# Diffusion-transformer block on one core: scores on four quarters of TensorE, the first norm one step further ahead through two DMA passes, and a new order of the projections

## What was changed

The scores of both halves of a tile are issued together, with the head's column tile swapped in the second half, and go to banks 0 and 1 for tile 0 and, in the loop and the last step, to a third bank (the one that the transposed probabilities used) and bank 0 for tile 1. The first norm of step s+2 is made in step s: VectorE turns 32x32 blocks into `x_ln`, four DMAs write `features` in DRAM and four read it back into `h1`, which is scaled in place at the start of the next step. TensorE no longer transposes those rows in the loop. In the loop, tile 0 scores follow the first values unit, the output projections run whole, each right behind its place, and the last three q/k projections follow both.

```diff
-UNITS = ["v0", "v1", "ln2t", "v2", "v3", "ln1t", "ff1_0", "ff1_1", "ff1_2", "ff1_3", "qk0", "qk1", "qk2", "qk3",
-         "qk4", "qk5", "qk6", "ff2_0", "ff2_1", "o0", "qk7", "o1"]
+UNITS = ["v0", "ln2t", "v1", "v2", "v3", "ff1_0", "ff1_1", "ff1_2", "ff1_3", "qk0", "qk1", "qk2", "qk3", "qk4",
+         "ff2_0", "ff2_1", "o0", "o1", "qk5", "qk6", "qk7"]
...
+def score_bank(t, half, this):
+
+    return half if t == 0 or isinstance(this.before, int) else (2, 0)[half]
...
+def column_tile(h, half):
+
+    return h if half == 0 else 1 - h
...
+            def sort_features(turned_before, sent):
+
+
+                sp.wait_ge(turned1_made, turned_before)
+                for g in range(P // BLOCK):
+                    sp.dma_start(features[:, :, g, :, :].rearrange("f k t q -> k f (t q)"),
+                                 turned1[g * BLOCK:(g + 1) * BLOCK, :, :, :].rearrange("k f t q -> k f (t q)")).then_inc(features_in, 16)
+                sp.wait_ge(features_in, sent)
+                by_chunk = features.rearrange("(c j) k g t q -> c (j k) g t q", c=DC)
+                for c in range(DC):
+                    for t in range(TILES):
+                        sp.dma_start(h1[:, c, t * P:(t + 1) * P].rearrange("p (g q) -> p g q", q=BLOCK),
+                                     by_chunk[c, :, :, t, :]).then_inc(h1_in, 16)
...
                 for i in range(HP):
-                    pair = HP * half + i
                     for b in range(2):
                         tok = slice(t * P + b * SEQ, t * P + (b + 1) * SEQ)
-                        for h in range(2):
-                            rows = slice(DH * h, DH * (h + 1))
-                            last = pe_mm(s_ps[half][rows, i * P + b * SEQ:i * P + (b + 1) * SEQ],
-                                         qk[rows, pair, tok], qk[rows, PAIRS + pair, tok], True, True)
-                last.then_inc(s_done[2 * t + half], 1)
+                        for half in range(2):
+                            pair = HP * half + i
+                            for h in range(2):
+                                rows, at = slice(DH * h, DH * (h + 1)), DH * column_tile(h, half)
+                                last = pe_mm(s_ps[score_bank(t, half, this)][at:at + DH, i * P + b * SEQ:i * P + (b + 1) * SEQ],
+                                             qk[rows, pair, tok], qk[rows, PAIRS + pair, tok], True, True)
+                            if i == HP - 1 and b == 1:
+                                last.then_inc(s_done[2 * t + half], 1)
...
             def step(s):
                 prev, this, nxt = turns(pe, s)
                 sent = pe.snap(s * 64)
-                left_by_step(prev, this)
-                scores(0, 0, this)
-                scores(0, 1, this)
+                left_by_step(this)
                 values(0, this)
+                scores(0, this)
+                rows2_transposed(prev)
                 values(1, this)
-                rows2_transposed(prev)
-                scores(1, 0, this)
-                scores(1, 1, this)
+                scores(1, this)
                 values(2, this)
                 values(3, this)
-                rows1_transposed(nxt)
                 for u in range(4):
                     ff1(u, prev)
-                for u in range(7):
+                for u in range(5):
                     project_qk(u, nxt)
                 attend(0, this, sent)
                 ff2(0, prev)
                 ff2(1, prev)
-                project_out(0, this, pairs=range(0, HP))
+                project_out(0, this)
                 attend(1, this, sent)
-                project_out(0, this, pairs=range(HP, PAIRS))
-                project_qk(7, nxt)
                 project_out(1, this)
+                for u in range(5, 8):
+                    project_qk(u, nxt)
...
+            def scale1_in_place(d, arrived):
+                dve.wait_ge(h1_in, arrived)
+                hv = h1[:, :, :].rearrange("p c (b k) -> p c b k", b=NB)
+                nc.vector.tensor_tensor(hv, hv, mod_t[:, SC1, :, bass.ds(d * NB, NB)].unsqueeze(3).to_broadcast([P, DC, NB, SEQ]),
+                                        ALU.mult).then_inc(scaled1, 1)
+
+            def turn_rows1(far):
+                for t in range(TILES):
+                    dve.wait_ge(xn1_made[t], far.made)
+                apart(dve, dve_passed, far.made)
+                nc.vector.transpose(turned1.rearrange("p f t q -> p t f q"),
+                                    xn1.rearrange("p t (f k) -> p t f k", k=BLOCK)).then_inc(turned1_made, 1)
...
@@ DVE, end of first_step @@
+                far = far_turn(dve, 0)
                 ln2_stats(0, this)
                 ln2_rows(0, this)
                 project_biased(1, this)
+                ln1_stats(far, 48)
+                ln2_stats(1, this)
+                ln1_rows(far)
+                ln2_rows(1, this)
+                turn_rows1(far)
@@ DVE, step @@
+                scale1_in_place(dve.snap(s + 1), dve.snap(s * 64))
                 maxima(0, 0, this)
...
                 turn_probs(1, 0, this)
                 turn_probs(1, 1, this)
+                ln1_stats(far, loads)
+                dve.wait_ge(written[0], stores)
+                ln1_rows(far)
+                turn_rows1(far)
                 att_low(0, 0, this)
```

More of the change, by code:

```diff
@@ L28 @@
 SH1, SC1, SH2, SC2 = range(4)
-UNITS = ["v0", "v1", "ln2t", "v2", "v3", "ln1t", "ff1_0", "ff1_1", "ff1_2", "ff1_3", "qk0", "qk1", "qk2", "qk3",
-         "qk4", "qk5", "qk6", "ff2_0", "ff2_1", "o0", "qk7", "o1"]
+UNITS = ["v0", "ln2t", "v1", "v2", "v3", "ff1_0", "ff1_1", "ff1_2", "ff1_3", "qk0", "qk1", "qk2", "qk3", "qk4",
+         "ff2_0", "ff2_1", "o0", "o1", "qk5", "qk6", "qk7"]
 BANK = {unit: i % 3 for i, unit in enumerate(UNITS)}
+BANK["ln1t"] = 1
 END_BANK = {"ln2t": 1, "ff1_0": 2, "ff1_1": 0, "ff1_2": 1, "ff1_3": 2, "ff2_0": 0, "ff2_1": 1}
 LAST_BANK = {"o0": 1, "o1": 0, "ff2_0": 2, "ff2_1": 0}
+def score_bank(t, half, this):
+    return half if t == 0 or isinstance(this.before, int) else (2, 0)[half]
 def by_pe(this, n):
     return n if this.before == 0 else 4 + n
+def column_tile(h, half):
+    return h if half == 0 else 1 - h
 class Turn:
@@ L61, in turns, with far_turn @@
     return [Turn(counts[i + 1], counts[i]) for i in range(3)]
+def far_turn(engine, s):
+    return Turn(s + 3, s + 2) if isinstance(s, int) else Turn(engine.snap(s + 3), engine.snap(s + 2))
 def count_halves(engine, s, this):
@@ L155, in dit_block_kernel @@
         turned_rows = [nc.dram_tensor(f"turned_rows{t}", (P, P // BLOCK, PAIRS, BLOCK), F32, kind="Internal").ap() for t in range(TILES)]
+        turned1 = x_ln[:, :, :].rearrange("p t d -> p (t d)").rearrange("p (f t q) -> p f t q", t=TILES, q=BLOCK)
+        features = nc.dram_tensor("features", (DIM // BLOCK, BLOCK, P // BLOCK, TILES, BLOCK), F32, kind="Internal").ap()
         gate_rows = nc.dram_tensor("gate_rows", (BATCH, 2, DIM), F32, kind="Internal").ap()
@@ L160, in dit_block_kernel @@
         pt_ps = ctx.enter_context(nc.psum_tensor("probs_t_ps", [P, HALF], F32))
+        s_ps.append(pt_ps)
         av_ps = [ctx.enter_context(nc.psum_tensor(f"att{i}", [P, HALF], F32)) for i in range(2)]
@@ L165, in dit_block_kernel @@
         stage_in, small_in, w_hi_made, w_lo_made = sems("stage_in", 3), sems("small_in", 3), sem("w_hi_made"), sem("w_lo_made")
-        filled, ident_made, bias_made = sem("filled"), sem("ident_made"), sem("bias_made")
+        filled, ident_made = sem("filled"), sem("ident_made")
         c_exp_made, silu_step, c_t_done = sem("c_exp_made"), sem("silu_step"), sem("c_t_done")
@@ L174, in dit_block_kernel @@
         qk_done, ff1_done, ff2_done, o_done = sems("qk_done", 8), sems("ff1_done", 4), sems("ff2_done", 2), sems("o_done", 2)
+        turned1_made, features_in, h1_in = sem("turned1_made"), sem("features_in"), sem("h1_in")
         turned_made, written, moved = sem("turned_made"), sems("written", 2), sems("moved", 2)
@@ L224, in load_x @@
             def load_x(d, turn):
-                hold(sp, xn1_made[1], turn.before)
                 src = x_v[d] if isinstance(d, int) else x_v[bass.ds(d, 1), :, :, :].squeeze(0)
+                if isinstance(d, int):
+                    hold(sp, xn1_made[1], turn.before)
                 sp.dma_start(x_ln[:, :, :], src).then_inc(x_in, 16)
+            def sort_features(turned_before, sent):
[9 more added lines that the diff above has]
+                                     by_chunk[c, :, :, t, :]).then_inc(h1_in, 16)
             def load_res(d, turn):
@@ L251, in write_turned, with read_turned @@
                 sp.dma_start(turned_rows[t], turned[t]).then_inc(written[t], 16)
-            def read_turned(t, s, this):
-                sp.wait_ge(written[t], sp.snap(s * 16))
+            def read_turned(t, stores, this):
+                sp.wait_ge(written[t], stores)
                 sp.wait_ge(av_done[t], this.before)
@@ L295, in _ @@
                 load_small(i)
+            load_x(2, Turn(3, 2))
```

(103 more changed lines are left out.)

## The computation

```python
# x (64, 64, 256), c (64, 1, 256), HEADS, DH = 16, 64, INNER = 1024, MLP = 1024
mod = silu(c) @ W_mod + b_mod
sh_msa, sc_msa, g_msa, sh_mlp, sc_mlp, g_mlp = jnp.split(mod, 6, axis=-1)
x = x + g_msa * attention(layernorm(x) * (1 + sc_msa) + sh_msa, W_qkv, W_out, b_out)   # softmax, scale 1/8
x = x + g_mlp * ff(layernorm(x) * (1 + sc_mlp) + sh_mlp, W1, b1, W2, b2)               # exact gelu
```

## Baseline

| | before |
|---|---|
| median of 3 runs | 741.96 us |
| profiled execution | 740.17 us, span 738.4 us |
| TensorE (PE) busy | 701.5 us, 95% |
| VectorE (DVE) / ScalarE (ACT) / GpSimd (POOL) busy | 438.9 / 309.1 / 231.2 us |
| granted TensorE clock, mean | 1.00 |
| two steps of the loop, from the start of the scores | 45.26 and 44.40 us |
| TensorE busy in those two | 43.82 and 42.62 us |
| DMA share in those two | 0.24 and 0.23 |
| DMA packets | 50306, of them 7024 under 512 B |

### Profiler output for the unedited kernel

One profiled execution on the slowest core, in us unless ns is written; L12 is line 12 of the kernel. 1 busy time (PEld: TensorE's weight loads), 2 busy tenths in 40 slices (PEclk: granted clock), 3 DMA queues, 4 the chain that ended last, 5 costly groups with the idle time before them and its releaser, 6 DMA issues.

```text
span 738.4 us, 20421 instructions
## 1 busy us (share of the span) xinstructions
PE 701.5 (95%) x8518; PEld 657.2 (89%) x8518; DVE 438.9 (59%) x855; ACT 309.1 (42%) x537; POOL 231.2 (31%) x325
## 2 busy tenths in 40 slices
PE   6999999999999999999999999999999999999997
PEld 5888888998989899898998989899898999989996
DVE  5575828467392764928457392764928457393754
ACT  3564524335253452534335253452525335253442
POOL 1033325042341413325042341423325142341422
PEclk9999999999999999999999999999999999999999
DMA  8631040322203122041322213223031321303101
GB/s 278 167 102 31 29 129 29 114 71 79 77 28 123 62 101 83 28 128 28 114 71 71 86 28 114 71 94 89 30 125 32 114 71 62 95 28 114 59 2 44
DMA packets 50306, 59.07 MB, mean 80 GB/s; under 512 B 7024, under 2 KB 44848, under 8 KB 50288
## 3 DMA queue, kind: packets, MB, share of 16 engines
q1 hardware_dynamic: 50288, 58.81, 25.1%
HBM read 39.79 MB, written 19.01 MB: 80 GB/s over the span
## 4 chain that ended last, share of the span: by engine, by line
DVE 36%; PE 30%; DMA 12%; POOL 8%; issue 8%; SPq 3%; ACT 2%; DVEq 0%; POOLq 0%
PE dense L336 24%; DMA probs_t<-turned_rows 5%; DMA turned_rows<-xn 5%; PE att L336 5%; DVE row_sum L806 4%; DVE h_lo L854 4%; DVE row_max L795 4%; DVE g_hi L868 3%; DVE stats L811 3%; DVE probs L800 3%; POOL x L1140 3%; POOL o_buf L1138 3%; DVE xn L883 3%; SPq L258 2%; DVE att_lo L891 2%
## 5 line engine op out<-in xcount | busy, mean ns | idle before, releaser
L336 PE MATMUL dense<-h_hi,wqkv_hi 128*128 128x256 f32 x512 | 147.9, 289 | 14.7 <-DVE h_lo L854 13.6
L336 PE MATMUL dense<-h_lo,wqkv_hi 128*128 128x256 f32 x512 | 145.4, 284 | 0.0
L336 PE MATMUL dense<-h_hi,wqkv_lo 128*128 128x256 f32 x512 | 145.3, 284 | 0.0
L891 DVE TENSOR_TENSOR att_lo<-att,att_hi 128x512 fp32r<-128x512 f32 x64 | 41.4, 686 | 136.7 <-ACT att_hi L619 136.7
L619 ACT ACTIVATE qk<-dense 128x512 f32<-128x512 f32 x128 | 76.3, 597 | 99.8 <-PE dense L336 99.8
L336 PEld LDWEIGHTS dense<-h_hi,wqkv_hi 128*128 128x128 f32 x512 | 98.6, 193 | 18.3 <-issue 16.9
L1138 POOL TENSOR_TENSOR y_buf<-y_buf,gate 128x256 f32<-128x256 f32 x31 | 22.8, 737 | 257.5 <-DVE y_buf L896 257.5
L336 PEld LDWEIGHTS dense<-h_lo,wqkv_hi 128*128 128x128 f32 x512 | 98.8, 193 | 0.0
L336 PEld LDWEIGHTS dense<-h_hi,wqkv_lo 128*128 128x128 f32 x512 | 98.7, 193 | 0.0
L619 ACT ACTIVATE att_hi<-att 128x512 fp32r<-128x512 f32 x64 | 35.0, 596 | 124.3 <-PE att L336 124.3
L1124 POOL TENSOR_TENSOR probs<-probs,row_inv 128x512 f32<-128x512 f32 x64 | 68.5, 1090 | 58.0 <-DVE row_inv L808 58.0
(11 more groups left out here) (98 smaller groups left out, 1614.3 us busy)
## 6 DMA issues: line engine op xcount, KB each, us to landing
probs_t<-turned_rows SPq DMA_DIRECT2D x112, 128.0 KB, 2.8
gate<-gate_rows SPq DMA_DIRECT2D x64, 128.0 KB, 3.0
turned_rows<-xn SPq DMA_DIRECT2D x14, 512.0 KB, 2.6
turned_rows<-probs SPq DMA_DIRECT2D x14, 512.0 KB, 3.5
x_ln<-in_x_dram SPq DMA_DIRECT2D x16, 256.0 KB, 2.8
x_res<-in_x_dram SPq DMA_DIRECT2D x16, 256.0 KB, 2.7
out_dram<-y_buf SPq DMA_DIRECT2D x15, 256.0 KB, 2.2
gelu<-in_L_cond_W_dram SPq DMA_DIRECT2D x5, 256.0 KB, 2.6
```

The source lines that it names most:

```text
L336: return nc.tensor.matmul(ps, a, b, start=start, stop=stop)
L891: nc.vector.tensor_tensor(att_lo[:, t, :, cols], av_ps[b][:, :].rearrange("p (i q) -> p i q", i=PAIRS), att_hi[:, t, :, cols].bitcast(F32) ...
```

## A guess before measuring

TensorE was taken to bound the loop: 4.1 to 4.2 us saved less about 2.1 of new wait nets 2.0 a step, 28 us in 14 steps, plus about 2 at the edges, against a 9 us stall: 720 us, range 709 to 733.

## On the chip

The edit cost 1.3% of the run time.

The changed kernel takes 751.53 us (4 runs, 748.24 to 752.51) against 741.25 us (4 runs, 740.33 to 743.0) of the kernel before: a ratio of 1.0132, 95% interval 1.0098 to 1.0165. It is slower by 10 us, where 720 was forecast. That is 1.3%: clear of the spread of the runs, and less than the 2% from which a change is called slower here.

A forecast was written before the change was run, and what follows sets the result against it.

The forecast's parts named there:

- the bare wait: Behind the second attend, the second output projection waits for the chain through att_hi and att_lo: about 2.1 us a step.
- TensorE bounds the loop: In the loop, TensorE is busy some 43 of 45 us of each step, so its queue's losses or gains move the end.
- the scores would go from 2.08 to 1.16 us a tile: Scores spread over all four quarters of TensorE should cost the same as an attend, saving 0.92 us twice a step.
- The clock, put at nothing: TensorE was taken to run the loop at full clock; no loss of clock was priced.
- The saving of 4.1 to 4.2 us a step: Per loop step: faster scores, no transposes of the first norm, and no waits for h_lo and probs_t.
- The wait for the turned probabilities: TensorE's wait for probs_t, 0.56 us a step, should vanish because the turned probabilities have longer.
- The net of 2.0 us a step: Saving less the new wait in each loop step: 2.0 us, times 14 steps 28 us.
- The one stall in step 1: Rows for step 2, turned only at the first step's end, stall maxima and second scores once, some 9 us.
- The round trip, forecast at 11 us: Writing 1024 and reading 2048 packets at about 59 ns each per engine: near 11 us.
- The strongest way to the other side: Small packets arrive late every step, VectorE holds maxima back; 3 us a step brings 750 us or more; slower overall: 0.06.

## Afterwards

### Why the prediction was wrong

The main cause of the slowdown is the place of the second output projection. It follows the second attend with nothing between, so that TensorE idles 2.13 us at 15 places for the copy and the low part of the attention output (32.0 us), and the idle time brings TensorE's clock down to half in 8 of the 14 loop steps of the profiled run. With half an output projection and one q/k unit put back between the two, and all else of the change kept, the kernel took 705.97 us, against 751.53 with the change and 740.92 before. So all the rest of the change is a gain of 35 us, and this one order costs 45.6.

The forecast had the bare wait, and priced it rightly. It missed by 31 us (720 against 751.53) because of two other steps, each worth about half of that: it left TensorE at full clock, and it made the saving of a step too large by 1.1 us, which is 15 us in 14 steps.

Point by point:

- **That TensorE bounds the loop, and that the scores would go from 2.08 to 1.16 us a tile: right.** The block took 1.16 us, and 2.08 again with only the swap of the column tile undone. The Trainium skill, TensorEngine Tiling (Array Packing), section Overview, says that the array can be used as four independent 64x64 tiles, and the trace agrees.
- **The new wait, forecast at 2.1 us a step: right.** Behind the attend stand two copies, 1.08 us together, and two subtractions, 1.29 us together; they left 2.13 us idle.
- **The clock, put at nothing: the first step that failed.** The forecast said "at full clock" from the kernel before, and carried that over to a kernel with a bare wait of 2 us in each step. In the changed kernel the granted clock went from 1.00 to 0.50 (2.4 to 1.2 GHz) for about 3.4 us behind that wait, in 8 steps, and an output projection took 4.43 us instead of 2.94. With 16 matmuls of no use issued into the wait, which stayed just as long, the kernel took 736.24 us: 15.3 us less by the medians, 12.1 by the spans of the profiled runs, which is 8 falls at 1.5 us. So the idle time has a second price, 12 to 15 us beside the 32.0 of the wait itself. The Trainium skill, TensorE: Matmul & The Clock Gate, section HAM oscillation — how this bites in real kernels, says that waits between groups of matmuls can throw the clock back to its lower level in every round of a loop, and that the loss is half of the time spent there. The trace agrees in the second, roughly (3.4 us at 0.50, 1.5 us lost). In the first it agrees in part: the clock fell in 8 rounds of 14, and the waits of the page's case are longer than the 2.13 us here.
- **The saving of 4.1 to 4.2 us a step: the second step that failed; a quarter of it did not come.** With the wait hidden a step took 41.32 us, 3.0 less than the 44.32 before. Two terms were wrong. The wait for the turned probabilities, 0.56 us a step, was to vanish because they have longer, and did not (7.1 us in all, from 7.9). They have less: from the start of the first tile's scores to its attend were 28.8 us (333.34 to 362.15) and are now 21.5 (342.39 to 363.86), since the scores come later and the attend two q/k units earlier. And the 1.84 us of faster scores were not worth 1.84. They bring TensorE sooner to `ff1` and the q/k units, while ScalarE's gelus are held up by a table load of 1.28 us and by VectorE's split of the gelus. With the scores back on two quarters, 1.84 us more of them, a step grew by 0.86 us only: `ff1` and the first q/k units took back 0.93. Of this, 0.27 us is a recorded wait for a gelu; for the rest the cause is argued, not shown. The two terms make 1.5 us and only 1.1 was missing, so some 0.4 us came in from parts of the step that no run takes apart.
- **The net of 2.0 us a step, 28 in all, was 0.9 in an undisturbed step**, 12.6 in 14 steps; 8 falls of the clock at 1.5 us took 12 of that back. From the second attend of step 1 to that of step 14 the loop gained 1.5 us in all (575.3 us against 576.8).
- **The one stall in step 1, forecast at 9 us: right in cause, and near in size partly by luck.** The round trip, forecast at 11 us, took 8.9, and TensorE's stall 7.24; some 2 us more are the half clock behind it, which the forecast did not have. With the rows turned earlier in the first step the kernel took 741.44 us, 10.1 less, of which 7.8 by the profiled runs with equal falls of the clock later on.
- **The strongest way to the other side, small packets that arrive late in every step: not what happened.** The changed kernel moved 98850 packets against 50306, but VectorE waited for their rows only once, in step 1, and TensorE with it. That this way to a loss named 750 us or more, and 751.53 was measured, is chance.

Adding up for the profiled runs (746.4 against 738.4 us): up to the second attend of step 1 the changed kernel loses 5.4 us (the stall with its half clock and the wait in the first step, less what the faster scores gain), the 13 steps after that gain 1.5, and the end, with one more wait and one more fall of the clock, loses 4.1.

What stays open is why the clock fell in 8 steps and not in 14 behind equal waits. With the scores on two quarters, the same 2.13 us of wait and fewer small gaps before it, it fell in 2 only; the runs do not tell whether the gaps decide or something else that this moved. Not tried either: the wait hidden and the rows turned earlier at once. With the wait hidden alone the stall in step 1 stayed (8.4 us).

### What to carry to other kernels

A unit that needs the result of the unit just before it, through other engines, wants at least their whole chain of independent work between the two: read that chain off the trace (here 2.2 us, one and a half q/k units), and look at what the old order had put there before moving it. Price a bare wait of a tensor-bound loop as itself (here 32.0 us) and then ask for the half clock that may follow it (here another 12 to 15); if the wait cannot be hidden, useless matmuls that fill it can pay (here 12 to 15 us). And a saving that makes the bounding engine arrive earlier is only worth what the next releaser leaves of it.

### What the runs showed of the hardware

- Behind an idle spell of only 2.13 us in a step of 43.4 us, the clock dropped from 1.00 to 0.50 for about 3.4 us; the same spell filled with 16 matmuls of 128x256 left it at 1.00.
- Whether it drops differs from step to step of one run, behind the same wait: 8 of 14 steps in the changed kernel, 2 of 14 with slower scores (one profiled run of each).
- A 256 KB transpose by way of DRAM, in 4 writes of 256-byte runs and 4 reads of 128-byte runs, took 8.9 us from the end of VectorE's block transpose to the first use, and 8.1 us with the rows turned earlier in the first step.
- 64 matmuls of 64x64 took 1.16 us on four quarters of TensorE and 2.08 us on two, the same products and the same banks.
